# One key and query operand of 105 rows for all scores, the position table of all heads folded in the prologue, values in bursts of four column groups

### Which function is being tuned?

```python
rel = jnp.clip(r[:, None] - r[None, :], -64, 64) + 64
a_q, a_k, a_v = Eq[rel], Ek[rel], Ev[rel]
content = jnp.einsum('bhld,bhmd->bhlm', q, k)
rel_k = jnp.einsum('bhld,lmd->bhlm', q, a_k)
rel_q = jnp.einsum('bhmd,lmd->bhlm', k, a_q)
pos_pos = jnp.einsum('lmd,lmd->lm', a_q, a_k)
logits = (content + rel_k + rel_q + pos_pos) * scale
attn = jax.nn.softmax(logits, axis=-1)
out = jnp.einsum('bhlm,bhmd->bhld', attn, v) + jnp.einsum('bhlm,lmd->bhld', attn, a_v)
...
x = x + attention(xn) + ffn(xn)
```

### What was edited?

- One operand set instead of two: `keys` holds all 16 heads, with 64 columns of padding ahead of the keys and the first 64 keys repeated behind them, `qa` two groups of four heads. An operand has 105 rows: 96 for the six products, 3 for the maximum, and 6 for a rank-one correction (a number for each query and one for each key, each in three bf16 parts) that turns the scores of one side of the clipped range into those of the other. Matmuls for tiles on the left use the first 96 or 99 rows, the others all 105. The corrections' numbers are projected in the prologue (`side_d`).
- The wrapped key tile is one tile of 128 keys instead of two halves.
- The key part of the position table is made in the prologue for all 16 heads and both sides at once, folded to 128 columns a tile (`fold_chunk`: 32 bursts of 8 matmuls of 128 columns), and stays in SBUF. The query part is made one tile a step (`ql_tile`), stored twice side by side, read back skewed as 128 columns and added for a whole head (`add_skewed`). GpSimd unfolds a tile to 256 columns with a mask two steps ahead (`unfold`), and VectorE adds it to the 512 near scores in one instruction that also takes the running minimum.
- `values` runs in bursts in which all four column groups take part, in the first two and the last of its four steps, one step later than before.
- Value projection, the second half of the queries and the routing move from the prologue into the first steps of the loop.

```diff
--- before.py
+++ after.py
...
 KR = SLOTS * HD
-KX = KR + 3
-ONES = KR
+ROW_M, ROW_U, ROW_W = KR, KR + 3, KR + 6
+KX = K_LEFT = KR + 3
+K_ALL = KR + 9
 VW = HD + 2
...
+NF = 3
+NSK = 4
+LW, LT, LP = 2, 6, 11
+LROWS, LNEAR, LOUT = 4, 10, 16
...
-RQ_W = 16
...
+RQ_C = 4
+NCH = P // RQ_C
+AHEAD = 2
+V_STEPS = 4
...
+def key_cols(u):
+    return slice(P * (u + 1), P * (u + 2))
+def is_left(t, u):
+    return u != WRAP and u < t
...
 def runs(t, first, last):
     found = []
     for at in range(first, last):
-        col = (at - first) * P
-        for base, key, n in spans(t, key_tile(t, at)):
-            if found and found[-1][0] == base and found[-1][1] + found[-1][2] == key:
-                found[-1][2] += n
-            else:
-                found.append([base, key, n, col])
-            col += n
+        u, left = key_tile(t, at), is_left(t, key_tile(t, at))
+        if found and found[-1][0] == left and found[-1][1] + found[-1][2] == u:
+            found[-1][2] += 1
+        else:
+            found.append([left, u, 1, (at - first) * P])
     return found
...
+def ql_tile(n):
+    i = QL_FIRST * NT + n - QL_FROM
+    return divmod(i, NT) if n >= QL_FROM and i < STEPS else None
+def ql_count(hd):
+    if hd < QL_FIRST:
+        return -(-NT * (hd + 1) // QL_PER_CHUNK)
+    return QL_CHUNKS + NT * (hd + 1 - QL_FIRST)
+def skew_store_step(hd):
+    return NT * hd - 14
+def skew_load_step(hd):
+    return max(0, NT * hd - 10)
+def fold_step(hd):
+    return NT * hd - 4
...
-        ka, qa = sb("ka", [KX, 2, GH, S + 2 * PAD], BF16), sb("qa", [KX, 2, GH, S], BF16)
-        kb, qb = sb("kb", [KX, NH0, S], BF16), sb("qb", [KX, NH0, S], BF16)
...
+        keys = sb("keys", [K_ALL, H, KW], BF16)
+        qa = sb("qa", [K_ALL, 2, GH, S], BF16)
...
+        fold = sb("fold", [P, H, NT, P])
...
+        bandu = sb("bandu", [P, NF, 2 * WIN])
...
+                def skew_store(hd):
+                    sp.wait_ge(ql_ready, ql_count(hd))
+                    ge(sp, skew_in[hd % NSK], 16 * (hd // NSK))
+                    for copy in range(2):
+                        sp.dma_start(skew[hd % NSK][:, :, copy * P:(copy + 1) * P], tlin_of(hd)).then_inc(skew_out[hd % NSK], 16)
+                def skew_load(hd):
+                    ge(sp, folded, hd)
+                    sp.wait_ge(skew_out[hd % NSK], 32 * (hd // NSK + 1))
+                    src = bass.AP(skew.tensor, hd % NSK * P * NT * WIN + P, [[NT * WIN - 1, P], [WIN, NT], [1, P]])
+                    sp.dma_start(fq[:], src).then_inc(skew_in[hd % NSK], 16)
...
-                def rq_chunk(g, k, to):
-                    if k == 0 and g == 0:
-                        pe.wait_ge(tabs_ready, 1)
-                        pe.wait_ge(k_first, 16 * SLOTS)
-                    elif k == 0:
-                        for j in range(GH):
-                            pe.wait_ge(ka_in[j], 48 * g)
-                    for a in range(RQ_W):
-                        w = RQ_W * k + a
-                        keys = ka[:, g % 2].rearrange("k h (t c) -> k h t c", c=P)[:, :, w // P:w // P + NT, w % P]
-                        last = t_.matmul(to[:, a * ST:(a + 1) * ST], tabk[:, w // P, WIN - w:WIN - w + P], keys,
-                                         start=True, stop=True)
-                    last.then_inc(rq_done, 1)
...
+                def ql_later(n):
+                    if ql_tile(n):
+                        hd, t = ql_tile(n)
+                        if t == 0 and hd >= GH:
+                            pe.wait_ge(qa_in[hd % (2 * GH)], 64 * ((hd // GH + 1) // 2))
+                        pe.wait_ge(ql_ready, QL_CHUNKS + n - QL_FROM)
+                        t_.matmul(pk[:, 0:NXT], qa_of(hd)[0:KR, t * P:(t + 1) * P], tabq[:], start=True, stop=True).then_inc(ql_done, 1)
+                def fold_chunk(k):
+                    both = keys[0:K_LEFT].rearrange("k h (t c) -> k h t c", c=P)
+                    to = fold_bank(k)
+                    for a in range(RQ_C):
+                        c = RQ_C * k + a
+                        for side in range(2):
+                            last = t_.matmul(to[:, a * STEPS:(a + 1) * STEPS], tabk[:, side, (2 - side) * P - c:(3 - side) * P - c],
+                                             both[:, :, side:side + NT, c], start=side == 0, stop=side == 1)
+                    last.then_inc(fold_done, 1)
...
                         ge(pe, far_least, n)
                     to = bank(far_bank(n) if half else near_bank(n))
-                    for base, key, count, col in runs(t, NT // 2 * half, NT // 2 * (half + 1)):
-                        last = t_.matmul(to[:, col:col + count], queries[base], keys[base][:, key:key + count], start=True, stop=True)
+                    for left, u, count, col in runs(t, NT // 2 * half, NT // 2 * (half + 1)):
+                        rows = slice(0, KR if left else K_ALL)
+                        last = t_.matmul(to[:, col:col + count * P], qa_of(hd)[rows, row], keys_of(hd)[rows, P * (u + 1):P * (u + 1 + count)],
+                                         start=True, stop=True)
                     last.then_inc(far_done if half else s_done, 1)
                 def far(k, to, first, last_place, col):
                     hd, t = divmod(k, NT)
...
                     for at in range(first, last_place):
-                        p0, c0 = 0, col + (at - first) * P
-                        for base, key, count in spans(t, key_tile(t, at)):
-                            last = t_.matmul(to[p0:p0 + count, c0:c0 + P], keys[base][:, key:key + count], queries[base], start=True, stop=True)
-                            p0 += count
+                        u, c0 = key_tile(t, at), col + (at - first) * P
+                        rows = slice(0, K_LEFT if is_left(t, u) else K_ALL)
+                        last = t_.matmul(to[:, c0:c0 + P], keys_of(hd)[rows, key_cols(u)], qa_of(hd)[rows, t * P:(t + 1) * P], start=True, stop=True)
                     return last
                 def far_probs(k):
                     pe.wait_ge(rows_ready, k // QD + 1)
-                    pe.wait_ge(rows_shared, k // QD + 1)
                     ge(pe, tpx_read, k)
...
-                over = lambda keys, rows: [(what, c) for what in keys for c in rows]
-                first_rows, last_row, all_rows = range(QD - 1), (QD - 1,), range(QD)
-                quad_parts = (over((0, 1, 2), first_rows), over((3, 4), first_rows) + over((0, 1, 2, 3, 4), last_row),
-                              over((5, 6, 7), all_rows), over(("near", "nearA"), all_rows))
...
                             pe.wait_ge(val_in[hd % 2], 16 * (hd // 2 + 1))
-                        pe.wait_ge(tpx_read, QD * (q + 1) - 1)
-                        pe.wait_ge(tpy_read, QD * (q + 1) - 1)
+                        pe.wait_ge(tpx_read, QD * (q + 1))
+                        pe.wait_ge(tpy_read, QD * (q + 1))
                     if at == QD - 1:
                         pe.wait_ge(near_read, q + 1)
                         pe.wait_ge(nearA_ready, q + 1)
+                    for what in ((0, 1, 2, 3), (4, 5, 6, 7), (), ("near", "nearA"))[at]:
+                        for c in range(QD):
+                            tile = QD * q + c
+                            t = tile % NT
+                            if what == "near":
+                                table, probs = tabv[:, 0, :], nearT[:, c, :]
+                            elif what == "nearA":
+                                table, probs = tabv[:, 1, :], nearA[:, c, :]
+                            else:
+                                table, probs = vals[:, hd % 2, value_tile(t, what), :], probT[:, tile % NP, place(t, what), :]
+                            last = t_.matmul(po[CG * c:CG * c + VW, 0:P], table, probs, start=what == 0, stop=what == "nearA")
                     if at == 1:
-                        pe.wait_ge(tpx_read, QD * (q + 1))
-                        pe.wait_ge(tpy_read, QD * (q + 1))
-                    for what, c in quad_parts[at]:
-                        tile = QD * q + c
-                        t = tile % NT
-                        if what == "near":
-                            table, probs = tabv[:, 0, :], nearT[:, c, :]
-                        elif what == "nearA":
-                            table, probs = tabv[:, 1, :], nearA[:, c, :]
-                        else:
-                            table, probs = vals[:, hd % 2, value_tile(t, what), :], probT[:, tile % NP, place(t, what), :]
-                        last = t_.matmul(po[CG * c:CG * c + VW, 0:P], table, probs, start=what == 0, stop=what == "nearA")
+                        last.then_inc(pvt_done, 1)
...
+                    if k >= 6:
+                        pe.wait_ge((fold_dve, fold_act)[k % 2], (k - 6) // 2 + 1)
+                    fold_chunk(k)
...
+                def unfold(n):
+                    hd, t = divmod(n, NT)
+                    pool.wait_ge(folded, hd + 1)
+                    ge(pool, max_ready, n - NF + 1)
```

(119 more changed lines are left out.)

867 lines of the change are left out of this document (410 added, 457 removed).

### What did one profiled run look like?

One profiled execution on the slowest core, in us unless ns is written; L12 is line 12 of the kernel. 1 busy time (PEld: TensorE's weight loads), 2 busy tenths in 40 slices (PEclk: granted clock), 3 DMA queues, 4 the chain that ended last, 5 costly groups with the idle time before them and its releaser, 6 DMA issues.

```text
span 637.6 us, 17055 instructions; the slowest of 8 cores (620.6 to 637.6 us)
## 1 busy us (share of the span) xinstructions
PE 524.1 (82%) x6358; PEld 406.6 (64%) x6358; DVE 373.5 (59%) x1100; ACT 296.6 (47%) x705; POOL 191.0 (30%) x296
## 2 busy tenths in 40 slices
PE   0899565463899999859899999859899999988876
PEld 0577452242568888647688887647688887755654
DVE  4688463952456667736555667436366566655545
ACT  0214310641445666535555655517255566655653
POOL 8111260630313324213133232213221242144421
PEclk9977656555789999888999999869699999988879
DMA  8468896365835245569674445777635425453772
GB/s 227 140 197 257 240 149 194 117 179 185 261 123 160 86 134 170 168 199 276 216 194 114 136 119 153 228 212 254 178 94 154 122 77 159 111 173 99 84 88 77
DMA packets 104408, 103.65 MB, mean 163 GB/s; under 512 B 7948, under 2 KB 87711, under 8 KB 102280
## 3 DMA queue, kind: packets, MB, share of 16 engines
q1 hardware_dynamic: 102792, 99.42, 53.4%
q0 software_dynamic: 1536, 3.15, 3.9%
HBM read 63.56 MB, written 40.03 MB: 162 GB/s over the span
## 4 chain that ended last, share of the span: by engine, by line
PE 55%; DMA 23%; SPq 8%; DVE 4%; ACT 3%; issue 3%; another core or an unknown queue 2%; POOL 0%; POOLq 0%; DVEq 0%; ACTq 0%
PE po L661 13%; PE pk L568 7%; DMA prow<-prob 7%; PE lg L599 7%; DMA skew<-qlin 6%; PE tpx L612 6%; PE tpy L628 5%; SPq L345 5%; PE aux L698 4%; PE aux L706 3%; DMA vals_d<-vb 3%; PE tpy L612 3%; PE aux L684 2%; DMA opnd_a<-lo 2%
## 5 line engine op out<-in xcount | busy, mean ns | idle before, releaser
L943 ACT ACTIVATE probT<-tpx 128x512 f32<-128x512 f32 x128 | 77.1, 602 | 143.0 <-PE tpx L612 133.5
L1282 DVE TENSOR_REDUCE least<-lg 128x1 f32<-128x512 f32 x128 | 88.1, 688 | 73.8 <-PE lg L599 62.9
L661 PE MATMUL po<-probT,vals 128*18 128x128 f32 x2048 | 104.7, 291 | 5.4 <-ACT out L950 5.4
L1315 DVE TENSOR_REDUCE least<-lg 128x1 f32<-128x256 f32 (+1 forms) x128 | 54.9, 429 | 64.3 <-PE lg L599 62.9
L1024 POOL TENSOR_SCALAR mfull<-nmax 128x4 f32<-128x4 f32 x32 | 8.0, 249 | 268.0 <-DVE nmax L1322 267.8
L661 PEld LDWEIGHTS po<-probT,vals 128*18 128x18 f32 x2048 | 71.2, 102 | 23.5 <-issue 7.3
L955 ACT ACTIVATE prob<-lg,nmax 128x256 f32<-128x256 f32 x128 | 60.6, 473 | 50.3 <-DVE nmax L1322 42.1
L599 PE MATMUL lg<-ka,qa 96*128 96x128 bf16 (+5 forms) x288 | 74.6, 285 | 3.8 <-DVE least L1282 3.8
L568 PE MATMUL pk<-ka,tabk 99*128 99x32 bf16 x896 | 60.7, 234 | 12.9 <-DMA ka<-opnd_a 7.3
L599 PE MATMUL lg<-kb,qb 96*128 96x384 bf16 (+2 forms) x224 | 66.7, 316 | 0.0
L568 PEld LDWEIGHTS pk<-ka,tabk 99*128 99x128 bf16 x896 | 55.2, 115 | 16.5 <-issue 10.8
(11 more groups left out here) (186 smaller groups left out, 979.0 us busy)
## 6 DMA issues: line engine op xcount, KB each, us to landing
band<-skew SPq DMA_DIRECT2D x16, 1024.0 KB, 7.4
prow<-prob SPq DMA_DIRECT2D x96, 128.0 KB, 3.9
near<-prow SPq DMA_DIRECT2D x64, 128.0 KB, 4.2
wi<-in_wi SPq DMA_DIRECT2D x16, 512.0 KB, 5.8
xn<-in_wo SPq DMA_DIRECT2D x16, 512.0 KB, 5.1
skew<-qlin SPq DMA_DIRECT2D x14, 512.0 KB, 9.1
prow<-prob SPq DMA_DIRECT2D x32, 96.0 KB, 2.2
vals_d<-vb SPq DMA_DIRECT2D x1, 2160.0 KB, 18.7
```

What stands on the lines that cost most here:

```text
L661: last = t_.matmul(po[CG * c:CG * c + VW, 0:P], table, probs, start=what == 0, stop=what == "nearA")
L943: a.activation(places(NT // 2, NT), tpx[:], ACT.Exp, scale=-1.0).then_inc(tpx_read, 1)
L1282: v.tensor_reduce(found[:, 0:1], bank(far_bank(n)), AX.X, ALU.min).then_inc(far_least, 1)
L1315: v.tensor_reduce(found[:, 1:2], yb[:, end:], AX.X, ALU.min)
```

### How fast was the old version?

| what | value |
|---|---|
| time, median of 3 runs | 637.38 us (637.08 to 637.39) |
| the profiled execution: span of the slowest core | 637.6 us |
| spans of the eight cores | 620.6 to 637.6 us |
| TensorE busy, matmuls | 524.1 us (82%) |
| VectorE busy | 373.5 us (59%) |
| ScalarE busy | 296.6 us (47%) |
| GpSimd busy | 191.0 us (30%) |
| chain that ended last: TensorE, DMA, SyncE's queue | 55%, 23%, 8% |
| stretch 80 to 100 us: TensorE busy, granted clock | 12.0 us, 0.50 |
| stretch 120 to 180 us: TensorE busy, granted clock | 38.7 us, 0.60 |
| stretch 180 to 240 us: TensorE busy, granted clock | 58.4 us, 0.97 |
| stretch 240 to 300 us: TensorE busy, granted clock | 50.2 us, 0.89 |
| stretch 480 to 540 us: TensorE busy, granted clock | 59.4 us, 1.00 |

### Faster or slower?

Change in run time: -4.8%.

The changed kernel took 611.96 us (median of 4 runs, 604.69 to 619.71) against 637.23 us before. The ratio is 0.9516 with a 95% interval of 0.9431 to 0.9602: about 5% faster, not the 14% forecast. In two of its four runs (616.05 and 619.71 us) the cores of one die ran at a lower granted clock, so the ratio is taken from the other two, 604.69 and 607.88 us. The profiled execution took 604.69 us; its slowest core has a span of 602.9 us, 34.7 us less than before.

What follows compares the result with a forecast made beforehand. TensorE, busy 524 of 637.6 us, was taken to bound the kernel where the change acts. 637 - 52 - 45 - 12 - 25 + 15 + 25 = 543 us, plus 2 for the prologue's fold, gave 545 us, range 515 to 585.

Steps and rivals of the forecast that it cites:

- the price of the prologue's table: Prologue: 256 table matmuls of 128 columns instead of 32 take 17 us, up to 35 at half clock; 2 us added.
- the other terms: Whole kernel: 637 - 52 - 45 - 12 - 25 + 15 + 25 = 543 us, before 2 us for the prologue's fold.
- Values in bursts of four column groups: Loop's value matmuls: three stages a quad, 4.0 us, become eight rounds, 2.3 us; 54 us saved, counted as 45.
- The table's exit from the loop: Loop's position table: 48 bursts of sixteen matmuls, 1.09 us each, leave the loop, saving 52 us.
- The wait for the skewed stores: VectorE's 38.5 us wait for skewed-table stores: at one tile a step most goes, saving 25 us.
- One operand set and shorter instructions: Scores: one operand set ends the wrapped tile's half-tile matmuls and some splits, about 200 short matmuls, saving 12 us.
- The sum for the loop: Loop: savings of 52, 45, 12 and 25 us, against 15 for value projection and stores, 25 for coupling waits and clock.
- The strongest counter-case: Start slips 40 us awaiting key loads at half clock; late GpSimd unfolding holds VectorE at 4.0 us a step: 670 us; slower 0.04.

### Why was the prediction wrong?

Forecast were 545 us with a range of 515 to 585; measured were 612 us, a median 67 us higher. The direction was right. The main cause of the outcome is a loop 85.9 us shorter (429.4 instead of 515.3 us from the first to the last maximum), half of which a prologue longer by 41.2 us takes back, because the table's matmuls there read keys 256 bytes apart at 217 ns each. A tail 9.9 us longer takes another part: 637.6 - 85.9 + 41.2 + 9.9 = 602.8 us, but for rounding the 602.9 us of the profiled core. The miss of 58 us on that core is 39 us of prologue, 8 us of loop and 10 us of tail; the median of all runs lies another 9 us higher.

**The step that failed: the price of the prologue's table.** The change makes the key part of the position table in the prologue with 256 matmuls of 128 columns, in place of 1,024 of 32 columns, of which 768 ran in the loop. The prediction priced the 256 at the old spacing, 17 us ("up to 35 at half clock"), and added 2 us for them. They took 55.7 us, 217 ns each, and from 91 to 136 us TensorE did nothing else. The old matmuls started 58 ns apart, 1.8 ns a column, at granted clock 0.50 and 1.00 alike; the new ones took 1.7 ns a column. Both read keys that lie 256 bytes apart. The number of columns did not change (1,024 x 32 = 256 x 128), and the fold saved next to nothing of TensorE's time (1,024 x 58 ns = 59 us against 55.7 us). It moved about 45 us of it from the loop, where it was partly hidden, to a prologue in which VectorE and ScalarE only empty the banks behind it. What shows it is the run that read the same number of keys side by side: 106 ns at half clock, 56 ns once the clock had risen, first maximum at 104.2 instead of 139.2 us, and 573 and 574 us in place of 605 and 608 us. For the new matmuls this is tested; that the old ones, too, were held by the read and not by their weight loads, which were busy all the time as well, is inferred from the equal price of a column. With this term right, the forecast of the other terms, 543 us, plus 39 us would have been 582 us.

The Trainium skill, page "Advanced Engine Details and Errata", section "Memory Cachelines", states that SBUF has lines of 16 bytes, that at least two accesses have to hit a line to hide the memory's latency, and that a new line for each access costs. This case's traces agree: bf16 keys 4 bytes apart (four to a line) ran at 106 ns a matmul at half clock, as side by side, and keys 256 bytes apart at 217 ns. The Trainium skill, page "TensorE: Matmul & The Clock Gate", section "Wait — 56ns, not 53.3ns?", gives 106.7 and 55.6 ns from start to start for 128 columns at 1.2 and 2.4 GHz; the side-by-side run shows 106 and 56 ns.

**Values in bursts of four column groups: 45 us forecast, nothing measured in the changed kernel.** Two errors met. The row of 2.36 us for the old mixed stage was taken in a stretch at half clock (granted 0.50 from 420 to 427 us), beside rows at full clock. At full clock the three old stages take 0.84 + 1.31 + 0.85 = 3.00 us and the two new bursts 2.14 us, so 27 us of TensorE's time, not 45. And with the old order put back into the changed kernel TensorE was busy 22 us longer between 180 and 560 us, while the loop took the same 429.5 us. The new order was not tried in the kernel before, where TensorE has more to do, so a part of the gain that stays open below can be its.

**The table's exit from the loop: 52 us forecast, 28 us measured.** The 48 bursts were priced by their length, 1.09 us each, but they start 0.93 us apart, which makes 45 us. And with 15 of the 16 matmuls of every burst in the loop left out, 42 us of them, the kernel before took 28 us less. TensorE bounded the loop, as said, but not in each step.

**The wait for the skewed stores: 25 us forecast, 17 us measured.** VectorE stood 38.5 us until stores of the skewed query table had landed and freed its buffers. With the tables written elsewhere, so that it never waits for one, the kernel before took 623 instead of 640 us. The mechanism held; the size was a little high. All of it lay in the first 16 steps, with 15.8 us of the wait; the later 22.6 us of it cost nothing.

**One operand set and shorter instructions: 12 us forecast, at most 7 us measured.** That is with the values' order, the wrapped tile's halves and VectorE's three instructions all put back into the changed kernel: its loop grew by 6.8 us on the slowest core and by 3 us in the median of the cores, while the changed kernel's own loop came out 7.6 us longer in another run.

**The sum for the loop was near for the wrong reasons.** The terms added to 94 us less (134 less minus 40), and 85.9 us less were measured. The runs account for 29 + 17 + 7 = 53 us at most. Some 33 us stay open: half of them in the last 15 steps, where the slowest core of the kernel before has four pauses of about 2 us on a release that its profile cannot name, and a granted clock of 0.86 against 1.00. Two of its eight cores have no such pauses and take 37 us for these steps, as the changed kernel does, so this half is no gain in the step's work. That the changed kernel no longer loads a second set of queries and keys for every head during the loop is a possible reason, but only argued; no run took those loads alone away.

**The tail was left out of the sum.** The gathers of the experts' rows, which GpSimd issues during the last steps, land later against the shorter end of the loop: VectorE waits 15.7 us for them, and the tail is 9.9 us longer. The two cores of the kernel before whose last 15 steps took 37 us have tails of 31.9 and 35.7 us, with waits of 8.3 and 9.3 us for the same gathers, so most of the 16 us won in the last steps is paid back here. This is read from the traces, not tested.

The strongest counter-case was a start 40 us late, as the table waits for all key loads, with GpSimd holding VectorE at the old pace. The start came 41 us late, but from the matmuls themselves: they waited 6.5 us for the keys. The second half did not come true. VectorE waited 1.3 us in all for GpSimd's unfolding.

### What carries over to other kernels?

Before a matmul is priced from an old one of another width, divide the old time by its columns and look at it at both clock levels: a spacing that does not change with the granted clock (58 ns here) can be the time to read the operand, which grows with the columns (217 ns for four times as many). Work that moves out of a loop is worth there only what it held up (28 of 42 us here), and costs its full time where nothing runs beside it, so look first for what the prologue has idle. The same holds for a wait: 15.8 us of it were worth 17 us in the first steps, and 22.6 us of it nothing later. Where cores run the same program, compare them before a stretch is explained by the program. Compare rows of durations only at the same granted clock, and check by one run that the engine whose time is saved sets the pace after the change, too.

### What did the runs show of the hardware?

- Matmuls whose moving operand has bf16 elements 256 bytes apart took 1.70 ns a column with 128 columns (granted clock 0.50) and 1.83 ns with 32, the latter at granted clock 0.50 and 1.00 alike. At 4 bytes apart 128 columns took 106 ns at 0.50, as side by side, and 66 ns at 0.81.
- During the burst that read keys 256 bytes apart, TensorE was busy for 44.94 of 45.00 us and the granted clock stayed at 0.50 (1.2 GHz). With keys side by side it rose to 1.00 about 5 us after the burst's restart, and with keys 4 bytes apart the window later in the burst shows 0.81.
- A store of an eighth of the bytes hardly shortened the wait for it (31.9 instead of 38.5 us over six waits). That its place in the queues' order set when it landed, more than its size did, is a reading, not a test.
- Eight cores ran one program on data of their own and differed at the same place: its last 15 steps took 37.0 us on one and 58.1 us on another, in one execution.
